# Four transformer layers on one core: the key copies of the normalised layers are divided between VectorE and ScalarE

**Profile.** How to read it: one execution, slowest core, us unless ns; L and a number is a source line. 1 busy time by engine, 2 the same in 40 slices (tenths; PEclk the granted TensorE clock), 3 DMA queues, 4 the chain that set the end, 5 groups by cost and what they waited for, 6 DMA issues and landing times.

```text
span 697.5 us, 22149 instructions
## 1 busy us (share of the span) xinstructions
PE 620.1 (89%) x7315; PEld 428.9 (61%) x7316; DVE 549.9 (79%) x1651; ACT 482.9 (69%) x1163; POOL 390.9 (56%) x1098
## 2 busy tenths in 40 slices
PE   6926778999999998989999999999999999999976
PEld 1003545677777666666777776666666667676655
DVE  2715687888799899999978788887999999998622
ACT  1001545677788888888877677766788898888744
POOL 4003334345566676666665554455687788885522
PEclk7557898999999999999999999999999999999989
DMA  8682000111111111322111111311111110000000
GB/s 239 190 293 86 3 4 28 54 55 55 40 35 37 54 54 55 113 79 55 54 54 48 32 35 51 114 55 54 55 54 55 55 30 28 4 4 11 12 27 26
DMA packets 29085, 41.60 MB, mean 60 GB/s; under 512 B 5390, under 2 KB 26894, under 8 KB 28958
## 3 DMA queue, kind: packets, MB, share of 16 engines
q1 hardware_dynamic: 26394, 37.94, 17.5%
q10 hardware_dynamic: 2580, 2.25, 1.3%
HBM read 37.99 MB, written 1.40 MB: 56 GB/s over the span
## 4 chain that ended last, share of the span: by engine, by line
PE 64%; DVE 11%; issue 9%; ACT 4%; POOL 4%; DMA 2%; SPq 1%; DVEq 0%; ACTq 0%; POOLq 0%
PE bank L792 11%; PE bank L709 9%; PE bank L778 8%; PE bank L626 6%; PE bank L639 5%; PE bank L692 4%; PE bank L669 4%; PE bank L653 2%; PE bank L745 2%; PE bank L779 2%; ACT e L932 2%; PE bank L746 2%; DMA qkT<-mT 2%; PE bank L761 2%; PE bank L733 1%
## 5 line engine op out<-in xcount | busy, mean ns | idle before, releaser
L1289 DVE TENSOR_REDUCE mx<-bank 128x4 f32<-128x512 f32 x256 | 166.5, 681 | 21.6 <-PE bank L669 21.3
L932 ACT ACTIVATE e<-bank 128x512 f32<-128x512 f32 x256 | 138.5, 601 | 29.8 <-PE bank L692 28.5
L792 PE MATMUL bank<-w,gT 128*128 128x144 f32 (+1 forms) x640 | 106.1, 298 | 0.0
L709 PE MATMUL bank<-e,v 128*32 128x128 f32 x2048 | 84.7, 285 | 14.7 <-ACT e L932 14.7
L778 PE MATMUL bank<-h2A,wa 128*128 128x256 f32 x320 | 92.9, 386 | 1.6 <-ACT h2A L958 1.6
L792 PEld LDWEIGHTS bank<-w,gT 128*128 128x128 f32 (+1 forms) x640 | 85.4, 190 | 6.3
L1552 POOL TENSOR_TENSOR stack<-rem,stack 128x144 bf16<-128x144 f32 x128 | 57.8, 472 | 51.5 <-ACT stack L911 51.2
L626 PE MATMUL bank<-wa,hA 128*128 128x432 f32 x128 | 61.4, 562 | 11.6 <-DVE o L1310 10.9
L709 PEld LDWEIGHTS bank<-e,v 128*32 128x32 f32 x2048 | 50.1, 111 | 32.4 <-issue 21.8
L1567 POOL TENSOR_TENSOR m<-mx,zeros 128x16 bf16<-128x16 f32 x64 | 17.0, 266 | 89.5 <-DVE mx L1289 89.5
L982 ACT ACTIVATE gT<-bank 128x512 f32<-128x512 f32 (+1 forms) x96 | 48.5, 522 | 17.8 <-PE bank L779 17.1
(11 more groups left out here) (144 smaller groups left out, 1524.9 us busy)
## 6 DMA issues: line engine op xcount, KB each, us to landing
mod<-mod_scratch SPq DMA_DIRECT2D x64, 432.0 KB, 4.6
wa<-in_wcat SPq DMA_DIRECT2D x4, 576.0 KB, 5.9
qkT<-mT SPq DMA_DIRECT2D x128, 6.0 KB
ws_raw<-in_wlast SPq DMA_DIRECT2D x4, 414.6 KB
w<-in_w2cat SPq DMA_DIRECT2D x4, 360.0 KB, 7.4
x<-in_x ACTq DMA_DIRECT2D x4, 288.0 KB, 6.2
out_x<-x SPq DMA_DIRECT2D x8, 144.0 KB, 2.0
e<-in_wcat SPq DMA_DIRECT2D x2, 432.0 KB
```

What stands on the lines that cost most here:

```text
L709: mm = pe.matmul(bank[AV_BANK[par]][VW * a:VW * (a + 1), h * T:(h + 1) * T], v_flat[:, at_head:at_head + VW], e[:, par, g * GRP + a, :], s ...
L792: mm = pe.matmul(bank[W_BANK][:, u * C:(u + 1) * C], gT[0:k, par, c, u * T:(u + 1) * T], w2[0:k, w, c, :], start=(c == 0), stop=(c == FC - 1))
L932: act.activation(e[:, par, g * GRP:(g + 1) * GRP, :], bank[K_BANK[par][g]][:], ACT.Exp, scale=float(D) ** -0.5).then_inc(e_rdy[g], 1)
L1289: dve.tensor_reduce(mx[:, par, g * GRP:(g + 1) * GRP], bank[S_BANK[par][g]][:].rearrange("p (h k) -> p h k", k=T), AX_X, ALU.max).then_inc ...
```

**Starting point.**

| | before |
|---|---|
| median of 3 runs | 700.1 us (698.35 to 702.97) |
| profiled execution | 699.33 us, span 697.5 us |
| TensorE busy in the span | 620.1 us (89%) |
| VectorE busy | 549.9 us (79%) |
| ScalarE busy | 482.9 us (69%) |
| GpSimd busy | 390.9 us (56%) |
| chain that ended last | PE 64%, DVE 11%, issue 9%, ACT 4%, POOL 4% |
| mean granted clock | 0.946 |

**Task.**

```python
mod = jax.nn.silu(c) @ w_ada + b_ada
sh_msa, sc_msa, g_msa, sh_mlp, sc_mlp, g_mlp = jnp.split(mod, 6, axis=1)
xn = _ln(x, 1e-06) * (1 + sc_msa[:, None, :]) + sh_msa[:, None, :]
qkv = (xn @ w_qkv + b_qkv).reshape(B, N, 3, H, hd)
q, k, v = (qkv[:, :, 0], qkv[:, :, 1], qkv[:, :, 2])
q = _ln(q, 1e-05, qn_g, qn_b)          # layer 1: rmsnorm; layers 0, 2: nothing
k = _ln(k, 1e-05, kn_g, kn_b)
attn = jax.nn.softmax(jnp.einsum('bqhd,bkhd->bhqk', q, k) * scale, axis=-1)
o = jnp.einsum('bhqk,bkhd->bqhd', attn, v).reshape(B, N, C)
x = x + g_msa[:, None, :] * (o @ w_proj + b_proj)
xn2 = _ln(x, 1e-06) * (1 + sc_mlp[:, None, :]) + sh_mlp[:, None, :]
x = x + g_mlp[:, None, :] * (jax.nn.gelu(xn2 @ w1 + b1, approximate=False) @ w2 + b2)
```

**Change tried.** In the normalised layers the even batches' transposed keys are copied by VectorE, behind its query copy of the same batch at the end of the iteration; the odd batches' stay with ScalarE. The two semaphores that count the copies are counted by who does them. Everything else is untouched.

```diff
+KT_DVE = (0,)
...
+        def kT_on_dve(b):
+            return not normed(b) or b % 2 in KT_DVE
+
+        def nth_kT(b):
+
+            return sum(kT_on_dve(n) == kT_on_dve(b) for n in range(b + 1))
+
         def has_kT(eng, b):
-            if normed(b):
-                eng.wait_ge(kT_act, nth(b))
+            if kT_on_dve(b):
+                eng.wait_ge(kT_dve, nth_kT(b))
             else:
-                eng.wait_ge(kT_dve, nth(b))
+                eng.wait_ge(kT_act, nth_kT(b))
...
             def key_stack(b):      # ScalarE
 
-                if is_batch(b) and normed(b):
+                if is_batch(b) and not kT_on_dve(b):
                     act.wait_ge(tk_pe, b + 1)
                     ge(act, st_pe[1], b + 1 - QT_BUFS)
                     act.copy(kT[:, b % QT_BUFS], bank[TK_BANK[b % 2]][:].bitcast(BF16)).then_inc(kT_act, 1)
...
             def key_stack(b):      # VectorE
 
-                if is_batch(b) and not normed(b):
+                if is_batch(b) and kT_on_dve(b):
                     dve.wait_ge(tk_pe, b + 1)
                     ge(dve, st_pe[1], b + 1 - QT_BUFS)
                     dve.tensor_copy(kT[:, b % QT_BUFS], bank[TK_BANK[b % 2]][:].bitcast(BF16)).then_inc(kT_dve, 1)
```

**After the run.** The kernel now needs 0.66% more time.

| | before | after |
|---|---|---|
| median | 700.17 us (4 runs, 698.35 to 702.97) | 704.31 us (4 runs, 703.72 to 704.57) |
| ratio | | 1.0066, 95% interval 1.0034 to 1.0099 |
| span profiled, mean granted clock | 697.5 us, 0.946 | 701.9 us, 0.944 |

The change makes the kernel slower by 0.3 to 1.0%. From the page of the kernel after: engine busy times, the start of the chain, and the copies on VectorE and ScalarE by the trace's groups (duration ns min/median/max).

A forecast was written before the change was run, and what follows sets the result against it. It took VectorE and TensorE, both nearly full in layers 1 and 3, as the bound, the last-ending chain passing between them. Layer 3's 1.6 us and layer 1's 2 us made 700.1 + 3.6 = 703.7 us; it predicted 703.5 us, range 698.5 to 709.0.

The forecast's parts named there:

- The key stack is ready at the same time: Even batches, layers 1 and 3: key copy ends near 571.76 us on VectorE, 571.79 before; TensorE's scores start at the same time.
- ScalarE's freed microsecond becomes waiting: Behind the even key copy: ScalarE's freed 1.01 us turns into waiting for TensorE's product before its copy of q and k.
- The way to a faster kernel that the prediction named: Layer 1: relieved ScalarE starts exponentials up to 0.3 us earlier in each of 8 pairs, VectorE's waits swallow its push; 697.7 us.
- VectorE is pushed back by 0.45 us in layer 3, of which 0.2 us a pair reach the end: Layer 3: 0.68 us less a 0.24 us wait pushes VectorE about 0.45 us; about 0.2 us a pair reaches the end, 1.6 us.
- Layer 1 pays 0.25 us a pair, 2 us: Layer 1: VectorE feeds others without a pause, above all in four weight-split pairs; 0.25 us a pair, 2 us.
- a later wait of VectorE for ScalarE, 0.74 us: Layer 1, after the copy: a later wait of 0.74 us for ScalarE can swallow VectorE's push.
- The sum: Whole kernel: 3.6 us added to 700.1 us, giving 703.7 us.
- layer 3's term: Layer 3: 8 pairs at about 0.2 us each, 1.6 us added.

**Why the prediction came out near the measured time, and which of its terms were off.**

**The main cause.** VectorE gets a copy that occupies it for 0.6 us (start to start) at a point where it has little slack, and ScalarE loses one that nobody waited for. The kernel pays the part of these 0.6 us that VectorE's own waits don't swallow: about 0.1 us in each pair of layer 3, and about 0.5 us in each of the four pairs of layer 1 in which VectorE also splits weights right behind the copy. With the change taken out of those four pairs alone, the cost fell from 3.3 us to 1.1 us at equal clock (each run's time moved to a mean granted clock of 0.944 by the 4.2 us for 0.01 that 114 runs show, as the runs of one kernel span 5 us with the clock).

**"The key stack is ready at the same time": right.** VectorE's query copy and key copy one behind the other end 1.28 us after the query copy began (574.63 to 575.91 us); ScalarE's ended 1.40 us after it began (570.39 to 571.79 us). Starting on the key copy 0.1 us sooner moved no score matmul of layer 3 forward, for a DMA and the matmul ahead set their start.

**"ScalarE's freed microsecond becomes waiting": right but for one place.** In layer 3 ScalarE then waited 1.11 us for TensorE's product at the same place. With the change made and a useless copy of 1.04 us put on ScalarE where the old one had stood, the kernel was 3.1 us over the original at equal clock, against 3.3 us for the change alone. The way to a faster kernel that the prediction named, ScalarE's exponentials starting earlier in layer 1, did not show: in all 16 pairs they begin as long after the even query copy as before, within 0.02 us (1.65 to 1.68 us in layer 1's first six pairs). What the prediction had at nothing is a wait of 0.52 us of TensorE for the DMA of the maxima in layer 1, between batches 19 and 20. It is gone in all four traces in which ScalarE had given up its copies up to there, and it stands, at 0.40 to 0.59 us, in all four in which ScalarE had not, the one with the useless copy among them. So the relief seems to have paid about 0.5 us once; the times can neither show nor exclude that (0.2 us between the two kernels, give or take 0.9 us), and the way from ScalarE to that DMA is open.

**"VectorE is pushed back by 0.45 us in layer 3, of which 0.2 us a pair reach the end": both sizes missed.** The push was 0.10 us, and all of it reached the end. (The prediction counted the whole 0.68 us of the copy's record, but the next instruction begins 0.60 us after the copy's start.) The prediction took off only the 0.24 us of idle time that the row showed. But the instruction behind that wait also took 0.52 us before the change and 0.34 us after it, and the time from the query copy to the next instruction but one (L1304, L1312) grew only from 1.36 us (570.39 to 571.75) to 1.46 us (574.63 to 576.09). The longer record goes with GpSimd's addition beside it, first before, then after:

```profile
571.26 0.48 POOL L1593 TENSOR_TENSOR x<-x,gated 128x144 f32<-128x144 f32 x1
```
```profile
575.49 0.48 POOL L1601 TENSOR_TENSOR x<-x,gated 128x144 f32<-128x144 f32 x1
```

Before, the addition began 0.05 us ahead of VectorE's instruction, which ended 0.09 us behind it (571.83 and 571.74 us); after, it was nearly over when VectorE came. In all six pairs of layer 3 that have it, the row of before ends 0.09 to 0.10 us behind GpSimd's, three times at 0.52 us and three times at 0.36 us, and these three show no idle time ahead. So it is GpSimd's end, and not the wait, that the length follows; the later start freed VectorE of that as well. And what idle time stood ahead of the odd query copy, 0.27 us, did not stop it: the query copy came on time, and the instructions behind it were 0.10 us late again. Three rows of each kernel show how, first before, then after:

```profile
578.07 0.28 POOL L1504 TENSOR_TENSOR bs<-hs,zeros 128x48 bf16<-128x48 f32 x1
578.21 0.22 DVE L1231 SCALAR_TENSOR_TENSOR qrs<-qt,qrs 128x64 f32<-128x64 f32 x1
578.35 0.24 DVE L1304 RECIPROCAL rsum<-bank 128x16 f32<-128x16 f32 x1
```
```profile
582.40 0.28 POOL L1512 TENSOR_TENSOR bs<-hs,zeros 128x48 bf16<-128x48 f32 x1
582.45 0.32 DVE L1239 SCALAR_TENSOR_TENSOR qrs<-qt,qrs 128x64 f32<-128x64 f32 x1
582.69 0.25 DVE L1312 RECIPROCAL rsum<-bank 128x16 f32<-128x16 f32 x1
```

GpSimd hangs on VectorE's earlier results and kept the 0.10 us. Its small instruction now ends 0.23 us after VectorE's L1239 begins instead of 0.14 us, and VectorE's next instruction starts in both kernels just as GpSimd's ends (578.35 and 582.68 us); L1239 took 0.32 us instead of 0.22 us. The same spacing, 0.23 to 0.26 us after against 0.13 to 0.19 us before, stands in six pairs of layer 3, and in all twelve VectorE's row ends 0.07 to 0.09 us behind GpSimd's. The Trainium skill (SBUF — State Buffer, "SBUF: two separate sides") says that VectorE and GpSimd share a pair of ports as an exclusive lock, which an operation of VectorE with two SBUF inputs also needs against a GpSimd operation that reads SBUF; by that rule, the trace agrees. That this lock is the carrier was not tested by a run of its own. From there the 0.1 us reach TensorE, which newly waits for a maximum to free its bank (in layer 3 such waits sum to 1.1 us in five instead of 0.2 us in one):

```profile
586.56 0.40 PE L677 MATMUL bank<-qkT 60*128 60x128 bf16 x8 [0.22 <-DVE mx L1297]
```

So layer 3 cost 0.76 us in all, where 1.6 us were predicted.

**"Layer 1 pays 0.25 us a pair, 2 us": the place right, the sum about right, its make-up not.** The prediction saw that the pairs with a weight split have VectorE without a pause. In the run with the useless copy on ScalarE, whose clock stayed at 2.4 GHz through layer 1, that layer lost 2.4 us (from 0.79 to 3.21 us behind the original between batches 16 and 31), 1.93 us of it between batches 20 and 27, so 0.5 us in each split pair and 0.5 us in the other four together. In the kernel as changed layer 1 lost 2.9 us; without the 1.1 to 1.3 us that went to the low clock it was about 1.7 us, and that is so low because 0.57 us were won back between batches 19 and 20.

The prediction also let a later wait of VectorE for ScalarE, 0.74 us, swallow the push. It swallowed nothing in the pairs with a split: in the same pair after the change it is as long, for the instruction of ScalarE that ends it came as much later as VectorE did.

```profile
284.56 0.24 DVE L1265 COPY stack<-stack 128x320 bf16<-128x320 bf16 x1 [0.74 <-ACT stack L919]
```
Which wait carries the cost is not fixed. In the kernel as changed TensorE's product waits for VectorE's division to free its bank, 4.1 us in layer 1 against 1.3 us. With the split moved behind the division this wait was gone, and the change still cost 2.6 us at equal clock, through the maxima and through GpSimd. With the split cut to 16 of 1072 columns it cost 1.9 us, so the split makes these pairs dearer but is not the whole of it.

**The sum** of 3.6 us stands against 3.3 us at equal clock (2.5 to 4.1), because layer 3's term was 0.8 us too large and layer 1's, by the run with the useless copy, 0.4 us too small (by the changed kernel's own trace, without its low clock, 0.3 us too large). That the sum came so near is in part luck: it fits better than its terms do. The raw medians differ by 4.1 us. The profiled execution of the changed kernel also lost about 1.3 us to a stretch of TensorE at 1.2 GHz near 314 us. It is no necessary part of the cost: with the same order on VectorE and TensorE, and the same wait of 1.3 us, the run with the useless copy had the full clock there, while the run with the split moved behind the division had no such wait and yet the low clock at the same place (0.66 in the mean over 313 to 318 us). The Trainium skill (TensorE: Matmul & The Clock Gate, "What's actually happening") says that the hardware's look at TensorE's activity runs freely and isn't restarted by a kernel; by that, equal programs can differ in where the clock falls, and the runs agree: the mean granted clock of the kernel before lay anywhere from 0.939 to 0.953. Whether the change makes a low clock near 314 us more likely stays open.

**What to carry to other kernels.**

Moving a copy to the engine that does it faster (0.68 us against 1.01 us here) pays only if someone waits for the copy or for the engine it leaves; look at what stands right behind it on both engines. On the engine that receives it, the cost here was what the engine's own waits did not take up, and it differed pair by pair: look for the iterations that carry extra work, here the weight splits. Removing the one wait in which such a push shows does not remove the cost while other consumers hang on the same engine.

**What the runs showed of the hardware that I had not expected.**

- The runs of one kernel span 5 us here, most of it with the mean granted clock, 4.2 us for 0.01; effects of 1 to 3 us are read far better at equal clock, or from the starts of one instruction in two traces, than from raw medians.
- A VectorE instruction's record grows when a GpSimd instruction runs beside it: 0.52 us against 0.34 us for the same operation, ending 0.09 us behind GpSimd's. Such time is slack or cost that no idle time shows.
- Of eight traces the four with a lighter ScalarE lack a wait of about 0.5 us for a small DMA that the other four have; why is open.
- A push of 0.10 us survived idle time of 0.27 us on its own engine, as by the rows another engine, GpSimd, carried it around and held VectorE up behind it; no run tests that.
